# Row maxima in 32-by-64 tiles, the first adj chunk spread over more projection chunks, output projection in 64-query halves

## What was changed

Three things change. Each product of a unit of maxima, 32 rows by 128 queries, becomes two of 32 rows by 64 queries that write the two halves of the partitions; a unit is then 24 products. The output projection of 128 queries is cut in the same way. The eight pieces of the first adj chunk, and the two after them, are loaded in every second projection chunk from chunk 11 on, where they were loaded in successive chunks from chunk 1 on; the additions of 1e-6 and the transposes follow (one transpose a chunk from chunk 13, where there were two from chunk 2). The chunk at which the maxima begin stays 10.

```diff
-EPS_CH = 1
-TURN_CH = 2
+EPS_CH = 12
 KN_CH = 6
-MAX_CH = PIECES + TURN_CH
+MAX_CH = 10
...
             def early_loads(n):
 
-                if n in (EPS_CH, EPS_CH + 1):
-                    load_adj(0, n - EPS_CH)
-                elif EPS_CH + 2 <= n < EPS_CH + PIECES + 2:
-                    piece = n - EPS_CH
-                    sp.wait_ge(adjt_cp, 2 * piece - 2)
+                piece, late = divmod(n + 1 - EPS_CH, 2)
+                if not late and 0 <= piece < PIECES + 2:
+                    if piece >= 2:
+                        sp.wait_ge(adjt_cp, 2 * piece - 2)
                     load_adj(piece // PIECES, piece % PIECES)
...
                 for i, (l, r) in enumerate(pairs):
                     for h in range(4):
                         rows = slice(h * HD, (h + 1) * HD)
-                        mm = nc.tensor.matmul(banks[:, h, :], qnat[rows, k % 2, l, t * P:(t + 1) * P],
-                                              knat[rows, g, r, kc * 512:(kc + 1) * 512],
-                                              start=(i == 0), stop=(i == len(pairs) - 1))
+                        for half in range(2):
+                            q = t * P + half * 64
+                            mm = nc.tensor.matmul(banks[half * 64:half * 64 + 64, h, :], qnat[rows, k % 2, l, q:q + 64],
+                                                  knat[rows, g, r, kc * 512:(kc + 1) * 512],
+                                                  start=(i == 0), stop=(i == len(pairs) - 1))
...
                     for g in range(HG):
-                        mm = nc.tensor.matmul(bank[:, 0:D], attnT[:, k % 2, g, t * P:(t + 1) * P], woT[:, g, :],
-                                              start=(g == 0), stop=(g == HG - 1))
+                        for half in range(2):
+                            rows = slice(half * 64, half * 64 + 64)
+                            mm = nc.tensor.matmul(bank[rows, 0:D], attnT[:, k % 2, g, t * P + half * 64:t * P + half * 64 + 64],
+                                                  woT[:, g, :], start=(g == 0), stop=(g == HG - 1))
...
-                if EPS_CH <= n <= EPS_CH + PIECES:
-                    piece = n - EPS_CH
+                piece, late = divmod(n - EPS_CH, 2)
+                if not late and 0 <= piece <= PIECES:
                     add_eps(0, piece // PIECES, piece % PIECES)
...
-                if TURN_CH <= n < TURN_CH + PIECES:
-                    for kt in (2 * (n - TURN_CH), 2 * (n - TURN_CH) + 1):
-                        turn_adj(0, 0, kt)
+                if 0 <= n - EPS_CH - 1 < KT:
+                    turn_adj(0, 0, n - EPS_CH - 1)
```

## The computation

```python
def _L0_gnn_ref(node_state, adjacency, Wq, Wk, Wv, Wo, bo):     # x (8,2048,256), adj (8,2048,2048)
    q = split_heads(node_state @ Wq.T)
    k = split_heads(node_state @ Wk.T)
    v = split_heads(node_state @ Wv.T)
    scores = jnp.einsum('bhqd,bhkd->bhqk', q, k) / math.sqrt(HEAD_DIM)
    scores = scores + jnp.log(adjacency + 1e-06)[:, None, :, :]
    attn = jax.nn.softmax(scores, axis=-1)
    out = jnp.einsum('bhqk,bhkd->bhqd', attn, v)
    return out.transpose(0, 2, 1, 3).reshape(b, n, HIDDEN) @ Wo.T + bo
x = _layernorm(x + _L0_gnn_ref(x, adj, Wq, Wk, Wv, Wo, bo), axis=-1)
```

## Baseline

| what | value |
|---|---|
| median of three runs | 4143.32 us |
| profiled execution, its own time | 4144.27 us |
| span of the profile | 4142.5 us |
| granted TensorE clock, mean of the core | 0.993 |
| PE busy (matmuls) | 4021.9 us, 97% |
| PEld busy (weight loads) | 1321.8 us, 32% |
| GpSimd busy | 3708.3 us, 90% |
| VectorE busy | 3631.3 us, 88% |
| ScalarE busy | 2609.4 us, 63% |
| matmuls of the maxima, L598 | 12288, 847.3 us in all, 378 ns each |
| matmuls of the scores, L644 | 8192, 1186.1 us in all, 387 ns each |
| matmuls of weights and values, L697 | 8192, 1936.5 us in all, 593 ns each |
| matmuls of the output projection, L657 | 512, 145.5 us in all, 408 ns each |

### Profiler output for the unedited kernel

How to read it: one execution, slowest core, us unless ns; L and a number is a source line. 1 busy time by engine, 2 the same in 40 slices (tenths; PEclk the granted TensorE clock), 3 DMA queues, 4 the chain that set the end, 5 groups by cost and what they waited for, 6 DMA issues and landing times.

```text
span 4142.5 us, 94607 instructions
## 1 busy us (share of the span) xinstructions
PE 4021.9 (97%) x30992; PEld 1321.8 (32%) x30992; DVE 3631.3 (88%) x3619; ACT 2609.4 (63%) x4805; POOL 3708.3 (90%) x1259
## 2 busy tenths in 40 slices
PE   7899999999999999999999999999999999999997
PEld 4564222233332233323322333323222333322232
DVE  4677999999999999989999999989998999999992
ACT  3335666666666666666666666666666666666664
POOL 3226999999999999999999999999999999999997
PEclk9999999999999999999999999999999999999999
DMA  7985333543345333443345333543345433553320
GB/s 222 307 290 165 66 70 79 102 82 67 69 90 113 69 69 79 98 85 69 69 83 118 72 69 63 105 95 69 63 82 117 80 63 60 109 101 64 70 47 25
DMA packets 1434845, 395.37 MB, mean 95 GB/s; under 512 B 1281616, under 2 KB 1397456, under 8 KB 1434320
## 3 DMA queue, kind: packets, MB, share of 16 engines
q1 hardware_dynamic: 1434320, 388.87, 43.1%
HBM read 286.39 MB, written 84.41 MB: 90 GB/s over the span
## 4 chain that ended last, share of the span: by engine, by line
PE 37%; POOL 37%; issue 21%; SPq 4%; ACT 1%; DVE 1%; DMA 1%; POOLq 0%; ACTq 0%; DVEq 0%
POOL pw L1000 21%; PE ps L697 16%; POOL pw L1004 13%; PE ps L644 8%; PE ps L598 7%; PE ps L582 4%; SPq L388 2%; POOL attnT L1013 2%; ACT pw L752 1%; PE ps L657 1%; POOL rstd L1033 1%; PE ps L573 0%; SPq L449 0%; SPq L346 0%; DVE mpart L853 0%
## 5 line engine op out<-in xcount | busy, mean ns | idle before, releaser
L853 DVE TENSOR_REDUCE mpart<-ps 128x4 f32<-128x2048 f32 x1024 | 2340.4, 2286 | 233.5 <-PE ps L598 206.6
L1000 POOL TENSOR_TENSOR pw<-pw,adjT 128x2048 f32<-128x2048 f32 x512 | 2327.6, 4546 | 155.2 <-ACT pw L752 152.5
L752 ACT ACTIVATE pw<-ps 128x512 f32<-128x512 f32 x3072 | 1666.2, 595 | 1269.2 <-PE ps L644 1269.1
L697 PE MATMUL ps<-pw,vmain 128*33 128x512 f32 x8192 | 1936.5, 593 | 30.2 <-POOL pw L1000 27.4
L644 PE MATMUL ps<-qst,kmain 98*64 98x512 f16 x8192 | 1186.1, 387 | 33.7 <-ACT pw L752 17.5
L1004 POOL TENSOR_TENSOR pw<-pw,adjT 128x1024 f32<-128x1024 f32 x512 | 1216.7, 2376 | 0.3 <-ACT pw L752 0.2
L598 PE MATMUL ps<-knat,qnat 32*128 32x512 f16 x12288 | 847.3, 378 | 0.5 <-DVE mpart L853 0.4
L697 PEld LDWEIGHTS ps<-pw,vmain 128*33 128x33 f32 x8192 | 461.4, 110 | 831.2 <-issue 654.9
L834 DVE TENSOR_TENSOR pw<-ps,adjT 128x512 f32<-128x512 f32 x1024 | 680.0, 664 | 50.7 <-ACT ps L747 50.6
L644 PEld LDWEIGHTS ps<-qst,kmain 98*64 98x64 f16 x8192 | 375.5, 108 | 1004.0 <-issue 698.5
L747 ACT ACTIVATE ps<-ps 128x512 f32<-128x512 f32 x1024 | 621.7, 607 | 0.6 <-PE ps L644 0.6
(11 more groups left out here) (39 smaller groups left out, 812.8 us busy)
## 6 DMA issues: line engine op xcount, KB each, us to landing
adj_nat<-in_adj SPq DMA_DIRECT2D x2048, 64.0 KB, 2.3
qk_parts<-adjT SPq DMA_DIRECT2D x64, 512.0 KB, 3.9
qst<-qk_parts SPq DMA_DIRECT2D x192, 128.0 KB, 2.7
kmain<-qk_parts SPq DMA_DIRECT2D x192, 128.0 KB, 3.2
adjT<-in_x SPq DMA_DIRECT2D x32, 512.0 KB, 7.3
v_rows<-pw SPq DMA_DIRECT2D x32, 512.0 KB, 4.7
xb_rows<-pw SPq DMA_DIRECT2D x32, 512.0 KB, 5.9
knat<-qk_parts SPq DMA_DIRECT2D x32, 512.0 KB, 5.3
```

What stands on the lines that cost most here:

```text
L697: mm = nc.tensor.matmul(pvd[h * 64:h * 64 + VW, :], vmain[:, g, 2 * w + x // 2, 2 * s + h, :], pw[:, i % RB, x, :], start=(w == 0 and x < ...
L752: nc.scalar.activation(pw[:, i % RB, x, :], bank, ACT.Exp, scale=SCALE).then_inc(exp_b, 1)
L853: nc.vector.tensor_reduce(mpart[:, k % 2, :, t, kc], banks, AX_X, ALU.max).then_inc(max_red, 1)
L1000: nc.gpsimd.tensor_tensor(both, both, adjT[:, c % 2, 2 * w:2 * w + 2, :].unsqueeze(2) .to_broadcast([P, 2, 2, QC]), ALU.mult).then_inc(mul ...
```

## On the chip

Change in run time: -0.41%.

The changed kernel takes 4126.42 us, the median of six runs (4124.17 to 4131.22), against 4144.08 us for the kernel before (six runs, 4139.52 to 4146.78): a ratio of 0.9959 with a 95% interval of 0.9947 to 0.9971. It is 17.7 us faster, where 127 us were forecast. The profiled execution has a span of 4126.1 us.

What follows compares the result with a forecast made beforehand. TensorE, busy 984 of 1000 us, was taken to bound the attention passes, with GpSimd close behind at 958 us. The sum was 4143 - 112 (maxima) - 15 (adj loads), about 4016 us, with a range of 3960 to 4130 us.

Steps and rivals of the forecast that it cites:

- the maxima: In the attention passes, 64-column tiles take 0.11 us off each block; over 1024 blocks, 112 us less.
- the adj loads: In the projections, spreading adj gives back some of 18 us of TensorE idle time and neighbouring idle time: 15 us less.
- the output projection: Cutting the output projection to 64 columns gives a few us at most.
- a milder miss: At a unit's edges, the cost belongs to the change of row tiling and stays: 4128 us.
- that the loads would run ahead with 64 columns everywhere: At a unit's two edges, weights load ahead and most of about 0.19 us lost a unit goes.
- Three rounds and eight products side by side: In a unit of maxima, the 24 products still take three rounds, eight side by side.
- that TensorE bounds the passes: In the attention passes, TensorE needs about 3.44 us a block after the change, GpSimd's 3.54 takes over; 3.58 us taken.
- The fear that part is given back in the later, busier queues: In the projections, spreading adj loads queues that are already busy later, at a DMA share of 0.84.

## Looking back

### Why the prediction was wrong

The forecast was 4016 us: 112 us less from the maxima, 15 us less from the adj loads, a few us from the output projection. The kernel takes 4126.42 us, 17.7 us less than the 4144.08 us of the kernel before. The direction was right and the time lies in the range, but the largest term has the wrong sign. That the total comes out within 2 us of the 4128 us that the prediction put on a milder miss, in which the edge cost stays, is luck: the edges did stay, but 19.6 us lost in the maxima and 20.1 us gained in the output projection, neither of which that sum holds, cancel.

Four words are used below. A unit is the maxima of 128 queries by 512 keys, 12 products before and 24 after the change. An edge is the extra time when TensorE goes from one kind of item to the next. A block holds one unit, four score tiles and four value products. A pair is two blocks, taken from one large multiply of GpSimd to the next.

**The main cause of the outcome.** The gain comes from the two parts that had the small terms in the forecast, the adj loads (15 us) and the output projection (a few us), and the maxima, with the large term, take over half of it back. Spreading adj alone took the kernel from 4143.7 to 4131.5 us, 12.2 us less. Cutting the output projection into halves alone took it to 4123.6 us, 20.1 us less. The maxima in 24 products alone took it to 4163.3 us, 19.6 us more, and putting them back to 12 products in the changed kernel took 4126.4 us down to 4109.5 us. The three singles add up to 12.6 us less against 17.7 us measured, which agrees within their intervals, each 4 to 7 us to either side.

**Failed step: that the loads would run ahead with 64 columns everywhere.** The edge was seen rightly: about 0.09 us before a unit and 0.09 us after it, with the weights loaded only at the start. But it was put down to the number of columns alone. The form of a tile is its rows and its columns. The weights of the scores are 98 rows by 64 columns and those of the value products 128 by 33, and between items of these and of 128 by 64 no edge shows: from a score to the value products behind it 0.213 us, from value products to a score 0.425 us. The unit went from 32 by 128 to 32 by 64, still another form. Both edges stayed: 0.309 and 0.307 us after scores, 0.304 us from the last product to the scores in both kernels. In the output projection, which went from 128 by 128 to 128 by 64, the edge did vanish: from 0.311 to 0.217 us after scores, from 0.522 to 0.425 us after value products. When the unit itself was made of eight products of 128 rows by 64 columns with all waits kept, both of its edges at scores vanished too: 0.212 us and 0.212 us. So a change of columns alone costs an edge (the scores to the old output projection), and so does a change of rows alone (the scores to the new unit). The Trainium skill's page "TensorEngine Tiling (Array Packing)", under Key Properties, says: "Changing tiling mode (not just tile) drains the TensorE", and under Available Configurations it lists 32 by 128, 32 by 64 and 128 by 64 as configurations of their own. The traces agree with an edge at each change between these forms and put it at 0.09 to 0.10 us.

**The 24 products cost something, which the sum had at nothing.** Three rounds and eight products side by side were forecast, and the trace shows them. Yet the unit takes 0.783 us to the next score in place of 0.756 us, with the same 0.304 us after its last product. The 0.027 us lie between its first and last start. Products of one round start about 3.3 ns apart (medians over 950 units). In the last round four start within 0.010 us and eight within 0.023 us, which is 0.013 us; the other 0.014 us are the second round, which starts 0.240 us after the first and not 0.226 us. Over 1024 units that is 28 us of TensorE, and 19.6 us showed in the time.

**Failed step: that TensorE bounds the passes, so that 0.19 us a unit would give 0.11 us a block.** This was tested with a unit that has neither edges nor more streaming, eight products of 128 rows by 64 columns that stream 384 columns each. It takes 0.18 us less of TensorE a unit than 12 products (0.21 us by the medians), and the time was only 21.4 us less, 0.02 us a block. Had the edges gone as forecast, the gain would have been of about that size and not 112 us. The forecast read two averages, TensorE busy 984 us and GpSimd 958 us of 1000, and took the difference between 3.69 and 3.58 us for every block. The idle time of GpSimd is not spread so. In 400 of 474 pairs of blocks it was idle for less than 0.2 us: there GpSimd already set the pace, and TensorE's share of 98% was no sign that it bound the kernel. A pair without an output projection took 6.81 us (median), 3.41 us a block, which is already below the 3.58 us that were forecast. GpSimd's idle time over the passes is 147 us, and 127 us of it lie in the 93 pairs in which an output projection starts. Only those gave time back: against the kernel with 12 products and both other changes they fell from 742.4 to 708.0 us with the shorter unit, while the 418 pairs without a projection went from 2995.1 to 3003.7 us. The Trainium skill's page "Trainium Kernel Development and Optimization", under Performance Expectations, calls matmul busy time a bad metric for how close a kernel is to roofline, because matmuls are pipelined. Here TensorE's busy time fell from 983 to 959 us in 1000 for a gain of 0.5% in the launch.

**Time added to TensorE showed, most of what was taken away did not.** The 24 products added 0.027 us a unit and cost 0.019 us a block. Taking 0.18 us away gave 0.02 us a block. Of the cost of the 24 products alone, 12.1 us lie in the 93 pairs with an output projection and 8.6 us in the 418 others. The 12.1 us are more than the 5 us by which the units of those 93 pairs grew; how delays of the pairs ahead reach them was not traced.

**Mis-sized term: the output projection.** "A few us" were given to it. An item of 128 queries went from 1.063 to 0.960 us and its entry after scores from 0.311 to 0.217 us, 0.197 us in all, or 25 us over 128 items; alone it gave 20.1 us. It shows almost whole, unlike a cut in the unit, because it lies just in the pairs in which GpSimd waits: with the halves alone those 93 pairs fell from 765.4 to 741.0 us, and the 418 others did not fall (2990.1 and 2995.9 us).

**Right term: the adj loads.** 15 us were forecast, and the spread loads alone gave 12.2 us. In the changed kernel the first score of the passes starts at 339.2 us and not 350.9 us. TensorE was busy 42 of the 60 us from 60 us on and is now busy all of them, while the stretch from 180 us fell from 60.0 to 50.6 us. The fear that part is given back in the later, busier queues came true in part. The share of the DMA engines is no higher there than before (0.94 and 0.97), but the chain that ended last, which held TensorE's own work alone in the kernel before, now runs over the loads of x (start us, us, what; L447 issues a store):

```profile
203.89 1.17 SPq L447
205.11 7.00 DMA adjT<-in_x
212.15 1.97 PE ps L571 x8
```

The next x chunk is issued behind the stores and takes 7 us to land, and TensorE's transposes start when it has.

### What to carry to other kernels

Give neighbouring matmuls one tile form in rows and in columns: halving columns helped where the rows were already the same (20 us for 128 small items) and only added instructions where they were not. Before pricing a cut on an engine that is 98% busy, count in how many rounds the next engine is already without idle time, and see which items the other rounds hold: a cut in those items shows (20 us of 25 us here), a cut in every round does not (21 us of 180 us). Where two engines are nearly level, an addition can still cost most of itself (20 us of 28 us).

### What was not expected of the hardware

- A change of tile form costs TensorE 0.09 to 0.10 us each way, and the weights of the next form load only once it starts: 0.304 and 0.307 us against 0.212 us at the same two places with the waits unchanged, and 0.311 against 0.217 us ahead of the output projection.
- Twelve more products and twelve more weight loads of 32 rows, in three rounds as before, lengthen a unit by 0.027 us. Products that run side by side still start about 3.3 ns apart.
- The output projection in halves is shorter in itself: two halves side by side take 0.960 us to the next unit where the 128-column form took 1.063 us, with nearly the same edge behind them (0.309 and 0.312 us from the last product to the unit). Where a unit of the same tile form follows, they take 0.864 us. Why the halves are quicker inside was not tested.
